# Eight-layer hybrid network on one core: a written-out end for the two feed-forward stacks, a named activation table at the head of the norms, and routing of the experts' first sequence by itself

## The diff under test

It has four parts. The two feed-forward stacks no longer run eight more steps of their loop after the 96th; a list of work written out for each engine (`tail`) takes their place, and spreads the last work over all PSUM banks of the stage (`ps_f`, `ps_t`, `ps_s` beside `ps_m`); the helpers of the loop take the bank as an argument for that and are otherwise the same. The norm's ScalarE part begins by loading a table that holds both Ln and Exp. In the experts' stages the first sequence is routed into a bank of its own between the transposes and gets its own sigmoid, and VectorE waits for the second sigmoid ahead of the second sequence. The code of the tails has its gelu table loaded at named places.

```diff
     def scalar(self, act):
+
+        act.preload_act_table_set("natural_log_exp_and_others")
         self.factors(act, 0)
...
+    def turn(self, pe, b):
+        pe.wait_ge(self.centred, TPB * b + TPB)
+        for j in range(TPB):
+            last = pe.transpose(self.banks[b][:, P * j:P * j + P], self.Y[:, slot(TPB * b + j), :], self.ident[:, :])
+        last.then_inc(self.turned, 1)
+
     def tensor(self, pe):
         for b in range(B):
-            pe.wait_ge(self.centred, TPB * b + TPB)
-            for j in range(TPB):
-                last = pe.transpose(self.banks[b][:, P * j:P * j + P], self.Y[:, slot(TPB * b + j), :], self.ident[:, :])
-            last.then_inc(self.turned, 1)
+            self.turn(pe, b)
...
-        TAIL = 2
+        N, L, M = STEPS, SUPER - 1, SUPER - 2
+        f_bank, t_bank, s_bank = ([bank[:, 0:512], bank[:, 512:1024]] for bank in (ps_f, ps_t, ps_s))
+        m_bank = [bank[:, :] for bank in ps_m]
 
         def run(step):
 
-            for s in range(SUPER + TAIL):
+            for s in range(SUPER):
                 for k in range(TPB):
                     step(Now(s, k))
-
-        def exits(s, k):
-
-            return {(SUPER, 0): [SUPER - 4], (SUPER, 1): [SUPER - 3], (SUPER, 3): [SUPER - 2],
-                    (SUPER + 1, 3): [SUPER - 1]}.get((s, k), [])
...
+            def tail():
+                def scaled(o):
+                    wait(pool, inv_ready, o + 1)
+                    pool.tensor_tensor(probs[:, o % 2, :, :], probs[:, o % 2, :, :],
+                                       inv_sum[:, :].unsqueeze(2).to_broadcast([P, HEADS, SEEN]),
+                                       ALU.mult).then_inc(p_ready, 1)
+
+                def biased(m):
+                    wait(pool, xg_ready, m + 1)
+                    pool.tensor_tensor(xn[:, :], xn[:, :], ln_gb[:, m // B, 1:2].to_broadcast([P, S]),
+                                       ALU.add).then_inc(xn_ready, 1)
+
+                scaled(N - 2)
+                biased(M)
+                scaled(N - 1)
+                biased(L)
...
+            def tail():
+                def leave(e, banks):
                     at = slot(TPB * (e % B))
                     wait(dve, exit_full, e - SUPER + 5)
                     for n in range(2):
                         dims = slice(DH * n, DH * n + DH)
                         last = dve.tensor_tensor(
                             X[:, at:at + TPB, dims], X[:, at:at + TPB, dims],
-                            ps_f[:, 512 * n:512 * n + 512].rearrange("p (j d) -> p j d", d=D)[:, :, dims], ALU.add)
+                            banks[n].rearrange("p (j d) -> p j d", d=D)[:, :, dims], ALU.add)
                     last.then_inc(added, 1)
+
+                add_output(N - 3, m_bank[1])
+                shifted_logits(N - 1, 1)
+                sum_probs(N - 1, 1)
+                inverse(N - 1)
+                leave(SUPER - 4, f_bank)
+                add_output(N - 2, s_bank[0])
+                leave(SUPER - 3, f_bank)
+                add_output(N - 1, s_bank[1])
+                gated(M, 0, m_bank[0])
+                gated(M, 1, m_bank[1])
+                gated(M, 2, m_bank[0])
+                scaled_by_gain(L, f_bank[0])
+                add_down(M, m_bank[1])
+                gated(L, 0, t_bank[1])
+                gated(L, 1, s_bank[0])
+                gated(L, 2, s_bank[1])
+                add_down(L, f_bank[0])
+                leave(M, m_bank)
+                leave(L, t_bank)
...
+            def tail():
+                copy_weighed(N - 3)
+                copy_queries(N - 1, ps_f)
+                copy_keys(N - 1)
+                copy_turned(N - 2)
+                exp(N - 1, 1)
+                act.preload_act_table_set("gelu_and_others")
+                copy_weighed(N - 2)
+                gelu(M, 0, m_bank[0])
+                gelu(M, 1, m_bank[1])
+                copy_turned(N - 1)
+                gelu(M, 2, m_bank[0])
+                act.preload_act_table_set("natural_log_exp_and_others")
+                copy_weighed(N - 1)
+                square_centred(L, f_bank[0])
+                invert_deviation(L, f_bank[1])
+                act.preload_act_table_set("gelu_and_others")
+                gelu(L, 0, f_bank[0])
+                gelu(L, 1, f_bank[1])
+                gelu(L, 2, t_bank[0])
...
+            def tail():
+                def down(m, bank):
+                    for c, (lo, n) in enumerate(FF_CHUNKS):
+                        wait(pe, hid_ready, 3 * m + max(c + 1, 2))
+                        last = pe.matmul(bank, w_2[0:n, c, :], hidden[0:n, c, :], start=(c == 0), stop=(c == 2))
+                    last.then_inc(down_full, 1)
+
+                def leave(e, banks):
                     wait(pe, x_ready, B + e + 1)
-                    wait(pe, v_ready, STEPS)
-                    wait(pe, added, e - SUPER + 4)
                     for n in range(2):
                         for j in range(TPB):
-                            at = 512 * n + P * j
-                            last = pe.transpose(ps_f[:, at:at + P], R[:, e % B, P * j + n:P * j + n + P], ident[:, :])
+                            last = pe.transpose(banks[n][:, P * j:P * j + P], R[:, e % B, P * j + n:P * j + n + P],
+                                                ident[:, :])
                     last.then_inc(exit_full, 1)
+
+
+                wait(pe, v_ready, N)
+                wait(pe, qk_ready, 2 * N - 1)
+                turn(0, qT_full, ps_f)
+                wait(pe, qk_ready, 2 * N)
+                wait(pe, o_ready, N - 2)
+                turn(1, kT_full, ps_t)
+                wait(pe, x1_ready, N - 3)
+                wait(pe, mlog_ready, M + 1)
+                output(m_bank[1])
+                wait(pe, kT_ready, N)
+                wait(pe, diff_ready, N - 1)
+                scores(N - 1, TPB - 1)
+                wait(pe, p_ready, N - 1)
+                turn_probs(N - 2, 0)
+                wait(pe, xn_ready, M + 1)
+                wait(pe, w12_loaded, 48 * DEPTH)
+                gate(M, 0, m_bank[0])
+                wait(pe, x1_ready, N - 2)
+                gate(M, 1, m_bank[1])
+                wait(pe, pT_ready, N - 1)
+                wait_spread(pe, L, 2)
+                weigh_values(0)
+                wait(pe, qT_ready, N)
+                leave(SUPER - 4, f_bank)
+
+                wait(pe, o_ready, N - 1)
+                wait(pe, diff_ready, N)
+                output(s_bank[0])
+                wait(pe, p_ready, N)
+                turn_probs(N - 1, 1)
+                wait(pe, gelu_ready, 3 * M + 1)
+                gate(M, 2, m_bank[0])
+                wait(pe, pT_ready, N)
+                wait_spread(pe, L, 3)
+                weigh_values(1)
+                wait(pe, added, 1)
+                leave(SUPER - 3, f_bank)
+                wait(pe, o_ready, N)
+                output(s_bank[1])
+                wait(pe, gelu_ready, 3 * M + 3)
+                up(M, 0, m_bank[0])
+                wait(pe, x1_ready, N)
+                wait(pe, added, 2)
+                pe.matmul(f_bank[0], centre[:, :], R1[:, L % B, 0:S], start=True, stop=True).then_inc(cen_full, 1)
+                up(M, 1, m_bank[1])
+                wait(pe, msq_ready, L + 1)
+                pe.matmul(f_bank[1], mean[:, :], squares_m[:, :], start=True, stop=True).then_inc(var_full, 1)
+                wait(pe, hid_ready, 3 * M + 1)
+                up(M, 2, m_bank[0])
+                down(M, m_bank[1])
+
+
+                wait(pe, xn_ready, L + 1)
+                for c, bank in enumerate((f_bank[0], f_bank[1], t_bank[0])):
+                    gate(L, c, bank)
+                for c, bank in enumerate((t_bank[1], s_bank[0], s_bank[1])):
+                    up(L, c, bank)
+                leave(M, m_bank)
+                down(L, f_bank[0])
+                leave(L, t_bank)
...
+            act.preload_act_table_set("natural_log_exp_and_others")
             normed.factors(act, 0)
...
                     if c == 0:
+                        wait(dve, scored, 2)
                         groups(nxt)
                     if c == 1:
...
-            normed.scalar(act)
+            act.preload_act_table_set("natural_log_exp_and_others")
+            for b in range(B):
+                normed.factors(act, b)
+                if b == 2:
+                    normed.copy(act, 0)
+            normed.copy(act, 1)
+
+            act.preload_act_table_set("sigmoid_and_others")
             act.wait_ge(gate_full, 1)
-            act.activation(scores[:, :, :].rearrange("p t e -> p (t e)"), ps_out[0][:, 0:NT * EXPERTS],
+            act.activation(scores[:, 0:TPB, :].rearrange("p t e -> p (t e)"), ps_g[1][:, 0:TPB * EXPERTS],
+                           ACT.Sigmoid).then_inc(scored, 1)
+            normed.copy(act, 2)
+            normed.copy(act, 3)
+            act.wait_ge(gate_full, B)
```

(125 more changed lines are left out.)

29 lines of the change are left out of this document (16 added, 13 removed).

## The program it belongs to

```python
x = x + attn_a(layernorm(x))                 # causal attention
x = x + ffn0(layernorm(x))                   # six times: local attention + gated MLP
x = x + attn_b(layernorm(x))                 # channel attention
x = x + ffn0(layernorm(x))
x = x + window(layernorm(x))                 # window attention
x = x + moe(layernorm(x))
x = x + attn_t(layernorm(x))                 # attention over four time steps
x = x + moe(layernorm(x))

# ffn0, for each of 6 layers:
x = local_attention(shift_tokens(x)) @ Wo + x
xn = (s - mean(s)) / sqrt(var(s) + 1e-5) * g + b      # s = shift_tokens(x)
x = (xn @ W1a + b1a) * gelu(xn @ W1g + b1g) @ W2 + b2 + x

# moe: 16 experts in 4 groups, the best 2 groups, the best 4 experts
scores = sigmoid(x @ w_gate.T)
combine = weights of the 4 picked experts, divided by their sum
out = sum over experts of combine * ((silu(x @ w1.T) * (x @ w3.T)) @ w2.T) + shared experts
```

## Where the time went without the edit

| | |
|---|---|
| median time | 4245.45 us (3 runs, 4240.78 to 4245.94) |
| the profiled execution's own time | 4247.28 us |
| its span | 4245.6 us |
| TensorE busy | 4006.2 us (94%) |
| VectorE busy | 2978.2 us (70%) |
| ScalarE busy | 2677.8 us (63%) |
| GpSimd busy | 2202.9 us (52%) |
| mean granted TensorE clock | 0.971 of full speed |

### Profiler output for the unedited kernel

How to read it: one execution, slowest core, us unless ns; L and a number is a source line. 1 busy time by engine, 2 the same in 40 slices (tenths; PEclk the granted TensorE clock), 3 DMA queues, 4 the chain that set the end, 5 groups by cost and what they waited for, 6 DMA issues and landing times. The chain is left out here.

```text
span 4245.6 us, 163072 instructions
## 1 busy us (share of the span) xinstructions
PE 4006.2 (94%) x70752; PEld 2751.0 (65%) x70752; DVE 2978.2 (70%) x4823; ACT 2677.8 (63%) x4781; POOL 2202.9 (52%) x1306
## 2 busy tenths in 40 slices
PE   7999799999999999999689999999999999977959
PEld 5777466666666666666456666666666666656746
DVE  5666677777777777777467777777777777555443
ACT  5666567667676677666357676676776676544343
POOL 1000566666666666665066666666666666421313
PEclk9999999999999999999789999999999999988979
DMA  1000233323333233232033332323233232200000
GB/s 59 24 21 20 77 77 83 76 70 84 77 83 76 68 86 77 68 76 62 11 88 74 86 73 66 91 68 92 68 85 79 65 77 68 51 6 4 1 4 11
DMA packets 168208, 257.88 MB, mean 61 GB/s; under 512 B 32716, under 2 KB 64072, under 8 KB 165960
## 3 DMA queue, kind: packets, MB, share of 16 engines
q1 hardware_dynamic: 167496, 247.45, 23.5%
HBM read 44.95 MB, written 1.05 MB: 11 GB/s over the span
## 5 line engine op out<-in xcount | busy, mean ns | idle before, releaser
L406 POOL TENSOR_TENSOR ffn_qk<-ffn_cos_part,ffn_sin_part 128x1024 f32<-128x1024 f32 x384 | 905.0, 2357 | 456.2 <-DVE ffn_sin_part L454 456.2
L449 DVE TENSOR_TENSOR ffn_cos_part<-ffn_ps_f,all_table 128x1024 f32<-128x1024 f32 x384 | 470.2, 1225 | 562.5 <-ACT ffn_squares L558 562.5
L412 POOL TENSOR_TENSOR ffn_qk<-ffn_qk,ffn_norms 128x1024 f32<-128x1024 f32 x384 | 731.2, 1904 | 256.9 <-ACT ffn_norms L569 248.9
L654 PE MATMUL ffn_ps_f<-ffn_w_qk,ffn_R 128*128 128x512 f32 x1536 | 750.4, 611 | 21.7 <-ACT ffn_v_rows L637 14.8
L421 POOL TENSOR_TENSOR ffn_probs<-ffn_probs,ffn_inv_sum 128x1024 f32<-128x1024 f32 x192 | 365.6, 1904 | 374.1 <-DVE ffn_inv_sum L491 374.1
L558 ACT ACTIVATE ffn_squares<-ffn_ps_f 128x512 f32<-128x512 f32 x768 | 453.7, 597 | 87.0 <-PE ffn_ps_f L654 82.3
L454 DVE TENSOR_TENSOR ffn_sin_part<-ffn_ps_f,all_table 128x512 f32<-128x512 f32 x768 | 491.0, 681 | 0.0
L702 PEld LDWEIGHTS ffn_ps_t<-ffn_probsT,ffn_values 64*64 64x64 f32 x24576 | 379.1, 136 | 147.6 <-ACT ffn_probsT L625 75.5
L461 DVE TENSOR_REDUCE ffn_sum_sq<-ffn_squares 128x16 f32<-128x1024 f32 x384 | 464.0, 1208 | 0.0
L664 PEld LDWEIGHTS ffn_ps_t<-all_ident,ffn_qk 128*128 128x128 f32 x3072 | 354.4, 141 | 111.1 <-issue 107.5
L625 ACT ACTIVATE ffn_probsT<-ffn_ps_t 128x1024 f32<-128x1024 f32 x192 | 196.0, 1021 | 361.2 <-PE ffn_ps_t L691 361.2
(11 more groups left out here) (356 smaller groups left out, 6571.3 us busy)
## 6 DMA issues: line engine op xcount, KB each, us to landing
ffn_values<-ffn_v_rows SPq DMA_DIRECT2D x1248, 128.0 KB, 2.4
ffn_values<-ffn_v_rows SPq DMA_DIRECT2D x576, 64.0 KB, 2.0
ffn_w_qk<-in_Wqkv SPq DMA_DIRECT2D x12, 1024.0 KB, 5.3
attn_a_w_pair<-in_a_qkv SPq DMA_DIRECT2D x32, 192.0 KB, 2.3
ffn_w_v<-in_Wqkv SPq DMA_DIRECT2D x12, 512.0 KB, 5.9
ffn_w_o<-in_Wo SPq DMA_DIRECT2D x12, 512.0 KB, 5.3
ffn_w<-in_W SPq DMA_DIRECT2D x12, 341.0 KB
attn_a_w_out<-in_a_out SPq DMA_DIRECT2D x32, 64.0 KB, 1.8
```

What stands on the lines that cost most here:

```text
L406: pool.tensor_tensor(qk[:, g, :], cos_part[:, :], sin_part[:, :], ALU.add).then_inc(summed, 1)
L412: pool.tensor_tensor(view, view, norms[:, g, :].unsqueeze(2).to_broadcast([P, HEADS, DH]), ALU.mult).then_inc(qk_ready, 1)
L449: dve.tensor_tensor(cos_part[:, :].rearrange("p (h e) -> p h e", e=DH), ps_f[:, :].rearrange("p (h e) -> p h e", e=DH), cos, ALU.mult)
L654: pe.matmul(ps_f[:, 512 * (c % 2):512 * (c % 2) + 512], R[:, s % B, P * k:P * k + P], w_qk[:, s // B % 2, 512 * c:512 * c + 512], start=Tr ...
```

## On the chip

The edit saved 1.4% of the run time.

The changed kernel takes 4187.43 us (median of 4 runs, 4185.50 to 4192.27) against 4245.21 us before (4 runs). The ratio is 0.9863, 95% interval 0.9851 to 0.9875: 57.8 us less. The profiled execution has a span of 4185.5 us, 60.1 us under the one of before.

The account below looks back on a forecast made before the run. In the stacks' ends no engine was taken as the limit, but one chain of dependences. Ends 30, table loads 14 and experts' heads 8 sum to 52 us: 4245-52 = 4193 us, 8 times in 10 between 4178 and 4213.

Parts of the forecast that it names:

- the ends of the stacks: Ends of both feed-forward stacks: written-out lists let the last attention step precede the pending MLP; 15 us each, 30 us.
- The split of that term: Each stack's end: last MLP's input about 13 us sooner, a further 4 us out of the last MLP; 15 us counted.
- six PSUM banks instead of two: Last MLP of each stack: gate and up get six banks where two had to be freed in turn; 4 us.
- waits not seen: Stacks' ends: some of the 13 and 4 us would be lost to these, so 15 us counted per stack.
- The table loads: Norms of three stages, Exp loads absent: 4 us first stage, 5.0 us each time attention and second experts; 14 us.
- The experts' routing: Experts' heads: picking starts about 7 us sooner, hidden behind remaining routing; first gate and up bind next; 4 us each, 8 us.
- The rival of the prediction: Stacks' ends: fixed order makes an in-order engine wait, 18 us more each instead of 15 less; 4259 us; slower 0.02.

## Review

### Why the prediction was right on the time, and which terms were mis-sized

The prediction gave 4193 us, 52 us less, from three terms: 30 us in the ends of the two feed-forward stacks, 14 us for the alternating table loads in the norms, 8 us at the heads of the two experts' stages. Measured were 4187.43 us, ratio 0.9863 (0.9851 to 0.9875), 57.8 us less.

The main cause, the ends of the stacks: right in its mechanism and near in size. The prediction was that a list written out for each engine lets the last attention step go ahead of the pending MLP, that of the last sequence but one, 15 us in each stack. With both stacks ended by the loop again and all else changed the kernel took 4214.8 us (0.9936 of before), so about half of the whole gain comes from there: some 30 us by the ratios, 26 to 27 us by the traces, where the ends, from the copy of the last tile's values to the last addition into X, took 54.5 and 55.0 us before and 41.4 and 41.6 after. Within it the largest single cause that was found is one place in ScalarE's list. In the old loop the exp of the last attention step stood behind three gelus and two table loads of the pending MLP and started 6.3 us after its operand was ready; GpSimd, then TensorE, then the last MLP waited for it. In the new list it starts 0.04 us after its operand. With this one operation put back behind the first two gelus, with a table load ahead of it, the two ends took 7.2 and 6.9 us longer and the kernel 4200.0 us: about half of what the ends are worth. Part of that is TensorE's clock: the wait emptied TensorE, the granted clock of that stretch fell to 0.68 before (a mean over 8 us, between its levels of 1.2 and 2.4 GHz), and the 128 matmuls that weigh the last values took 3.64 us in it instead of 2.07. The Trainium skill (PSUM — Partial Sum Buffer, Engine vs sequencer instructions) says that the queues of ScalarE, VectorE and GpSimd are strictly first in, first out; the trace agrees, with an exp that was ready at 2006.79 and started at 2013.10.

The split of that term failed. The prediction put 13 us ahead of the last MLP's input and 4 us into the last MLP itself, through six PSUM banks instead of two, and took 2 us off for waits not seen. In the first stack, from the last tile's v rows (1995.62 before, 1989.99 after) to the end of the last MLP's input on GpSimd (2037.05 and 2018.99) it is 41.4 us before and 29.0 after, so 12.4 us; from there to the last addition it is 13.05 and 12.42 us, so 0.6 us. With the last MLP put back on two banks this stretch took 14.4 us: the banks are worth 2.0 us here, not 4. On two banks the stretch is 1.3 us longer than before (14.39 against 13.05), and that went to what the new order does in it; by the trace TensorE does eight transposes of the sequence before it ahead of the last down projection there, but their share was not isolated. That the 15 us came near the 13.0 measured owes something to luck, as the 2 us taken off stand against the 3.4 that the last MLP did not give. Of the 26 to 27 us of the two ends the place of the exp accounts for 14.1 and the banks for 4; the other 8 us, from the order of the rest, were not taken apart.

The table loads: right. The prediction was that one named table at the head of each norm takes away the loads that alternate between Ln and Exp, worth 4 us in causal attention and 5 us each in time attention and the second experts' stage. With the named load alone on the kernel before, it took 4231.6 us, 0.9969 of before (0.9955 to 0.9983), 13.1 us for the forecast 14; the three stages shortened by 5.5, 4.7 and 4.7 us. The Trainium skill (ScalarE: Activation LUTs, Table sets: the hidden batching unit) says that Ln and then Exp need one load, since one set holds both; the trace agrees once the set is named: no load stands between them after, where there were four at line 105 in each of three stages before.

The experts' routing: the mis-sized term, 8 us forecast, 13 to 15 measured. The prediction was that with the first sequence routed by itself its picking is hidden behind the remaining routing, and that the first weighted chunk, which needs the picked experts' weights, reaches TensorE 4 us sooner in each of the two stages. With the old routing put back the kernel took 4199.3 us (0.9896), 14 us more by the ratios, and the two stages 8.0 and 7.3 us longer; in the profile of the kernel before they are longer than after by 13.1 us beyond the 4.7 of the table loads. The picking is hidden as forecast: TensorE goes from the first gates and ups to the chunk without a wait. But the chunk came 5.3 and 5.0 us sooner, in the first stage 19.96 us behind its start instead of 25.27. What the prediction left out is the clock behind it: with the old routing TensorE stood idle for 3.5 us until the picking was done, and then ran at a granted clock of 0.50 for the first 5 us of chunks, 16 instructions where the new order does 29 at 1.00, busy throughout in both. From the first weighted chunk on, the stages took 2.7 and 2.4 us longer with the old routing put back, and 1.5 us each in the profile of the kernel before, where the clock of those 5 us was 0.67.

Not in the sum, and not the change's as far as is known: channel attention went from 67.7 to 63.9 us and window attention from 187.0 to 188.9, with no new work but the named load, and the second stack shortened by 3 us more than its end. Across the seven kernels the two attentions range over 63.9 to 67.7 and 186.9 to 190.3 us; where channel attention was longest (67.7 and 66.4 us), its granted clock from 20 to 30 us after its start was 0.66 against 0.83 where it was shortest. The first of these two kernels had no named load there and the second had it, so the load does not settle it; the cause was not isolated. In the second stack it is the clock of the first 100 us, 0.85 or 0.90, which differed between kernels with the same stack code too. The rival of the prediction, that a fixed order makes an engine wait for a late operand, did not come about in sum: the ends are shorter in both stacks.

By the ratios the ends (some 30 us), the routing (14) and the tables (13) add up to the 57.8 us within their noise.

### What to carry to other kernels

When a software pipeline runs dry, read each in-order engine's list from the operand's side: an operation that feeds the longest remaining chain and starts microseconds after its operand was ready stands behind work that could follow it, and moving that one operation can be worth more than further buffers. Where a kernel alternates two functions, look for table loads between them in the trace and name one set that holds both ahead of the first. And price a wait of TensorE by the clock behind it too, not by its own length alone.

### What the runs showed of the hardware

A change of table cost hardly more than the load itself. The timeline of ScalarE in the time attention, kernel before:

```profile
4055.88 0.20 ACT L103 ACTIVATE attn_t_n_log_var<-attn_t_n_log_var 128x4 f32<-128x4 f32 x1
4056.11 1.28 ACT L105 ACT_TABLE_LOAD   x1
4057.40 0.20 ACT L105 ACTIVATE attn_t_n_rstd<-attn_t_n_log_var 128x4 f32<-128x4 f32 x1
```

From the end of the Ln (4056.08) to the start of the Exp pass 1.32 us, the load's 1.283 and next to nothing else. The Trainium skill (ScalarE: Activation LUTs, What ACT_TABLE_LOAD costs) states 1283 ns for the load, which the trace shows, and some 1380 ns more for a drain, about 2.66 us in all; between these small operations the second part does not appear, and the measurement decides.

TensorE's clock is part of the price of a wait. In the stretch behind the late exp the granted clock was 0.68 in the kernel before, and behind the wait for the picking 0.50 over 5 us with the old routing put back; in the changed kernel, without these waits, it was 1.00 in both places. And a stage with the same code, channel attention, took 63.9 us in the changed kernel and 66.4 us in the kernel with the last MLP on two banks, at granted clocks of 0.83 and 0.66 from 20 to 30 us after its start.
